# Reordering the openings of the second and third stage of a four-part transformer kernel

**Profiler page.** One profiled execution on the slowest core, in us unless ns is written; L12 is line 12 of the kernel. 1 busy time (PEld: TensorE's weight loads), 2 busy tenths in 40 slices (PEclk: granted clock), 3 DMA queues, 4 the chain that ended last, 5 costly groups with the idle time before them and its releaser, 6 DMA issues. The chain is left out here.

```text
span 4299.3 us, 62553 instructions
## 1 busy us (share of the span) xinstructions
PE 4074.6 (95%) x19148; PEld 2240.2 (52%) x19148; DVE 2495.8 (58%) x6112; ACT 1872.9 (44%) x4055; POOL 321.2 (7%) x225
## 2 busy tenths in 40 slices
PE   7999999999999999999995899995799999999998
PEld 3555555555555555555553445443455555555554
DVE  3644635526446265363554788885566666666665
ACT  2423424324244243342433777773355445554554
POOL 0000000000000000000001122222300000000000
PEclk9999999999999999999997999997899999999998
DMA  5103122041131310312203010113211011110110
GB/s 145 58 27 96 43 74 63 21 115 36 38 91 36 91 47 31 105 36 64 65 8 113 20 37 29 37 34 105 78 37 34 27 36 35 36 34 27 36 35 10
DMA packets 150608, 224.98 MB, mean 52 GB/s; under 512 B 8522, under 2 KB 77770, under 8 KB 149761
## 3 DMA queue, kind: packets, MB, share of 16 engines
q1 hardware_dynamic: 150401, 222.43, 17.1%
HBM read 178.96 MB, written 43.45 MB: 52 GB/s over the span
## 5 line engine op out<-in xcount | busy, mean ns | idle before, releaser
L796 PE MATMUL a_pj<-a_xT,a_wqo 128*128 128x400 f32 x1024 | 362.6, 506 | 6.3 <-issue 5.6
L832 PE MATMUL a_pj<-a_wv,a_cT 128*121 128x512 f32 x768 | 360.8, 592 | 0.0
L832 PE MATMUL a_pj<-a_wk,a_cT 128*121 128x512 f32 x768 | 353.7, 595 | 0.9 <-DVE a_cT L517 0.9
L2151 PE MATMUL c_pj<-c_wvT,c_cT 128*121 128x512 f32 x768 | 352.2, 594 | 0.0
L900 PE MATMUL a_pj<-a_qo,a_wqo 128*128 128x400 f32 x1024 | 350.0, 500 | 0.7 <-DVE a_qo L601 0.7
L1465 PE MATMUL b_o<-b_w_out,b_hT 128*128 128x512 f32 x800 | 348.9, 594 | 0.0
L1138 ACT ACTIVATE b_sgn<-b_w_raw,b_nt 128x2048 bf16<-128x2048 f32 x150 | 300.3, 2002 | 108.9 <-DVE b_nt L1267 67.1
L2148 PE MATMUL c_pj<-c_cT,c_wkT 128*128 128x361 f32 x1024 | 343.5, 474 | 0.0
L356 ACT ACTIVATE a_qo<-a_pj,a_bqw,a_qw 128x400 f32<-128x400 f32 x128 | 87.6, 684 | 502.9 <-PE a_pj L796 502.9
L1789 ACT ACTIVATE c_p<-c_p,c_low 100x361 f32<-100x361 f32 x512 | 301.6, 592 | 5.7 <-DVE c_low L2029 5.3
L342 ACT COPY a_pT<-a_tb 121x384 f32<-121x384 f32 x256 | 122.5, 479 | 412.7 <-PE a_tb L876 411.2
(11 more groups left out here) (260 smaller groups left out, 6298.2 us busy)
## 6 DMA issues: line engine op xcount, KB each, us to landing
a_wqo<-in_L_xattn_Wq_dram SPq DMA_DIRECT2D x32, 1024.0 KB, 5.2
a_wqo<-in_L_xattn_Wo_dram SPq DMA_DIRECT2D x32, 1024.0 KB, 5.5
ctxT<-a_cT SPq DMA_DIRECT2D x32, 726.0 KB, 4.0
c_cT<-ctxT SPq DMA_DIRECT2D x32, 726.0 KB, 5.1
a_c_in<-in_ctx_dram SPq DMA_DIRECT2D x32, 484.0 KB
c_f_in<-in_L_ffn_factors_dram SPq DMA_DIRECT2D x8, 1024.0 KB, 5.3
a_c_in<-in_ctx_dram SPq DMA_DIRECT2D x32, 238.0 KB
a_x_in<-in_x_dram SPq DMA_DIRECT2D x8, 800.0 KB
```

The costliest lines, as they stand in the source:

```text
L796: last = nc.tensor.matmul(pj_bank(part, u)[:, 0:GT], wq_set(h // 4)[:, c, h % 4 * HD:(h % 4 + 1) * HD], xT[:, c, :], start=c == 0, stop=c ...
L832: last = nc.tensor.matmul(out, cT[:, jn % 2, c, e * EW:(e + 1) * EW], w[:, c, :], start=c == 0, stop=c == DC - 1)
L2151: last = nc.tensor.matmul(out[0:EW, :], cT[:, kc, c, i * EW:(i + 1) * EW], wvT[:, c, :], start=c == 0, stop=c == DC - 1)
```

**Timings so far.**

| what | us |
|---|---|
| median of three runs | 4300.1 (4295.57 to 4300.18) |
| the profiled execution, its time / its span | 4301.11 / 4299.3 |
| PE / DVE / ACT / POOL busy over the span | 4074.6 / 2495.8 / 1872.9 / 321.2 |
| mean granted clock of PE, of full speed | 0.979 |
| second stage, opening 2286 to 2370: PE / DVE / ACT busy of 84; clock | 29.6 / 45.8 / 36.2; 0.58 |
| third stage, opening 2992 to 3019: PE / DVE busy of 27; clock | 12.5 / 20.2; 0.60 |
| third stage, opening 3019 to 3057: PE / DVE / POOL busy of 38; clock | 20.0 / 18.7 / 29.6; 0.69 |
| POOL's factor sums, first start to last end | 3009.95 to 3048.8 |
| wk: its DMA issued / landed after | 2977.5 / 7.8 |

**Task.**

```python
def ternary_quant(W):
    scale = jnp.mean(jnp.abs(W))                       # over the whole matrix
    return jnp.clip(jnp.round(W / (scale + 1e-08)), -1.0, 1.0) * scale

# second part, x_flat: 3200 x 512, N = 2048
z = x_flat @ ternary_quant(W_syn).T + b_syn            # W_syn: 2048 x 512
thresh = jax.lax.top_k(z, k)[0][:, -1:]                # k = 204
hidden = jnp.where(z >= thresh, jax.nn.relu(z), 0.0)
out = layernorm(x + hidden @ ternary_quant(W_out).T + b_out)

# third part: q and output in 8-bit integers, k and v in float
s = max(rowmax(abs(w)) / 127, 1e-8); qw = clip(round(w / s), -127, 127)   # wq, wo; the same for x by token
q = (qx @ qw.T) * (sx * sw) + bq;  k = cond @ wk.T + bk;  v = cond @ wv.T + bv
# attention with 16 heads, then the output product in integers; fourth part: x + sum over 8 factors
```

**Change tried.** Second stage: W_out gets four buffers of its own (`h`, `hT`, `below` and a new `v_raw`), and its load no longer waits for W_syn's. The tokens of tile 0 are loaded first and normalised first. Each chunk of W_syn is turned as it becomes ternary, and the product with the chunk before follows it. W_out's sums of absolute values are spread from the opening into tile 0; its scale, comparisons and turning stand within tile 0, after the fifth trial. POOL's comparison goes back to DVE. Third stage: each weight has a semaphore of its own, the loads are in the order bk, wk, tokens, wq, context, wv, wo; PE turns wk, then computes two keys, turns wv, computes values and a key, and so on; DVE normalises the tokens ahead of the integer weights; ACT evicts all turned weights.

```diff
@@ second stage
+        v_raw = sb("v_raw", [P, N])
+        raw = [[w_raw[:, c * CW:(c + 1) * CW] for c in range(WCH)], [h[:], hT[:].rearrange("p n q -> p (n q)"), below[:], v_raw[:]]]
 (sync)
+            sp.dma_start(x_in[:], x1_t[0]).then_inc(x_ld, 16)
             for c in range(WCH):
                 ... # W_syn, chunk c
-            sp.dma_start(x_in[:], x1_t[0]).then_inc(x_ld, 16)
+            sp.wait_ge(xn_set, 1)
+            sp.dma_start(x_in[:], x1_t[1]).then_inc(x_ld, 16)
             ... # four vectors
             for c in range(WCH):
-                sp.wait_ge(tern_set, c + 1)
-                sp.dma_start(chunk(w_raw, c), W_out[c * P:(c + 1) * P, :]).then_inc(w_ld[c], 16)
+                sp.dma_start(raw[1][c], W_out[c * P:(c + 1) * P, :]).then_inc(wo_ld, 16)
             sp.dma_start(x_res[:], x1_t[0]).then_inc(r_ld, 16)
-            sp.wait_ge(xn_set, 1)
-            sp.dma_start(x_in[:], x1_t[1]).then_inc(x_ld, 16)
 (gpsimd)
-                nc.gpsimd.tensor_scalar(chunk(neg, c), chunk(w_raw, c), neg_thr_w[:, w:w + 1], None, ALU.is_lt).then_inc(last_neg_set, 1)
 (scalar)
-            weight_sums(0)
-            evict_weights(0)
...
             ln_root(0)
             high_half(0)
+            for c in range(WCH):
+                weight_sum(0, c)
             ln_root(1)
-            weight_sums(1)
+            for c in range(WCH - 1):
+                evict_weights(0, c)
+            weight_sum(1, 0)
+            evict_weights(0, WCH - 1)
             high_half(1)
-            evict_weights(1)
+            weight_sum(1, 1)
             z_root(0)
             def tile(t, k, prev, prev2, more_z, more_ln):
                 evaluate(t, k, 0)
+                if not prev:
+                    weight_sum(1, 2)
                 evaluate(t, k, 1)
+                if not prev:
+                    weight_sum(1, 3)
...
                 if more_z:
                     z_root(t + 1)
+                if not prev:
+                    for c in range(WCH):
+                        evict_weights(1, c)
 (vector)
             norm_first(1)
+            weight_scale(0)
+            ternary(0, 0)
             norm_rest(1)
-            ternary(1)
+            for c in range(1, WCH):
+                ternary(0, c)
...
                 next_try(t, 4)
+                if not prev:
+                    weight_scale(1)
+                    for c in range(WCH):
+                        ternary(1, c)
 (tensor)
             turn(0)
-            for n in range(ZB):
-                hidden_in(0, n)
+            weight_total(0)
+            for c in range(WCH):
+                turn_weights(0, c)
+                if c:
+                    pe.wait_ge(wt_free, c * 4)
+                    hidden_in(0, c - 1)
+            pe.wait_ge(wt_free, NC_)
+            hidden_in(0, ZB - 1)
             turn(1)
-            turn_weights(1)
@@ third stage
+WEIGHTS = (1, 2, 0, 3)
 def order_c(part):
-        todo += [("qT", -1), ("q", -1), ("qq", -1)]
-        todo += [("K", -1, 0), ("K", -1, 1), ("V", -1, 0), ("K", -1, 2), ("V", -1, 1)]
+        todo += [("w", 1), ("K", -1, 0), ("K", -1, 1), ("w", 2), ("V", -1, 0), ("K", -1, 2), ("V", -1, 1)]
+        todo += [("w", 0), ("sw", -1), ("qT", -1), ("w", 3), ("q", -1), ("qq", -1)]
 (scalar)
             ln_root(0)
+            evict_weight(1)
+            act.wait_ge(b_ld, 16)
+            evict_key(0, 0, -1, 0)
+            evict_key(0, 0, -1, 1)
+            evict_weight(2)
+            evict_key(0, 0, -1, 2)
+            evict_weight(0)
             evict_queries(0, 0, -1)
+            evict_weight(3)
 (vector)
             query_scale(0)
             query_ints(0)
+            weight_ints(0, w_raw[0])
+            weight_ints(1, w_raw[3])
+            dve.wait_ge(v_ld, 64)
+            evict_value(0, 0, -1, 0, 0)
+            evict_value(0, 0, -1, 1, 0)
+            row_scales()
             norm_first(1, 1, 0)
             query_row(0, 0, -1, 0)
             evict_query(0, 0, -1, 0)
-            evict_value(0, 0, -1, 0, 0)
-            evict_value(0, 0, -1, 1, 0)
```

More of the change, by code:

```diff
@@ L989, in phase_b @@
         w_ld = [sem(f"w_ld{c}") for c in range(WCH)]
-        v_ld, made, const = sem("v_ld"), sem("made"), sem("const")
+        wo_ld, v_ld, made, const = sem("wo_ld"), sem("v_ld"), sem("made"), sem("const")
         asum_set, tot_full, scale_set, thr_set = sem("asum_set"), sem("tot_full"), sem("scale_set"), sem("thr_set")
-        neg_set, last_neg_set, tern_set, wt_full, wt_free = (sem(n) for n in ("neg_set", "last_neg_set", "tern_set", "wt_full", "wt_free"))
+        neg_set, tern_set, wt_full, wt_free = (sem(n) for n in ("neg_set", "tern_set", "wt_full", "wt_free"))
         x_ld, r_ld, y_st = sem("x_ld"), sem("r_ld"), sem("y_st")
@@ L1025, in _ @@
             rows = N // WCH
+            sp.dma_start(x_in[:], x1_t[0]).then_inc(x_ld, 16)
             for c in range(WCH):
-                sp.dma_start(chunk(w_raw, c).rearrange("p (n d) -> p n d", d=D),
+                sp.dma_start(raw[0][c].rearrange("p (n d) -> p n d", d=D),
                              W_syn[c * rows:(c + 1) * rows].rearrange("(n p) d -> p n d", p=P)).then_inc(w_ld[c], 16)
-            sp.dma_start(x_in[:], x1_t[0]).then_inc(x_ld, 16)
+            sp.wait_ge(xn_set, 1)
+            sp.dma_start(x_in[:], x1_t[1]).then_inc(x_ld, 16)
             for dst, src in ((syn_b, b_syn), (out_b, b_out), (gam, gamma), (bet, beta)):
@@ L1093, in _, with weight_sum, evict_weights @@
         def _(act):
[L1094 to L1104, removed]
+            def weight_sum(w, c):
+                if w:
+                    act.wait_ge(wo_ld, 16 * WCH)
+                else:
+                    act.wait_ge(w_ld[c], 16)
+                if w or c:
+                    act.wait_ge(asum_set, w * WCH + c)
+                nc.scalar.activation((sgn_v if w else sgn)[:], raw[w][c], ACT.Abs, accum_out=asum[:, w, c:c + 1]).then_inc(asum_set, 1)
+            def evict_weights(w, c):
+                for n in range(c * 4, c * 4 + 4):
                     act.wait_ge(wt_full, w * NC_ + n + 1)
                     src = tb[n % 2][:].bitcast(BF16)[:, 0:4 * P].rearrange("p (c q) -> p c q", c=4)
-                    c, m = divmod(n, 4)
+                    m = n % 4
                     dst = w_syn[:, :, n * P:(n + 1) * P] if w == 0 else w_out[:, m * 4:(m + 1) * 4, c * P:(c + 1) * P]
@@ L1192, in _, with weight_scale @@
             dve.wait_ge(const, 3)
-            def ternary(w):
+            def weight_scale(w):
                 dve.wait_ge(tot_full, w + 1)
                 nc.vector.tensor_reduce(wsum[:, w:w + 1], ob[:, w * WCH:(w + 1) * WCH], AX.X, ALU.add).then_inc(scale_set, 1)
-                dve.wait_ge(scale_set, 2 * w + 1)
+                dve.wait_ge(scale_set, 3 * w + 1)
                 nc.vector.tensor_scalar(scale[:, w:w + 1], wsum[:, w:w + 1], 1.0 / (N * D), None, ALU.mult).then_inc(scale_set, 1)
-                dve.wait_ge(scale_set, 2 * w + 2)
+                dve.wait_ge(scale_set, 3 * w + 2)
                 nc.vector.tensor_scalar(thr_w[:, w:w + 1], scale[:, w:w + 1], 1e-8, 0.5, ALU.add, ALU.mult).then_inc(thr_set, 1)
@@ L1202, in ternary @@
                 dve.wait_ge(thr_set, WINDOW + 2 * w + 2)
[L1203 to L1215, removed]
+            def ternary(w, c):
+                nc.vector.tensor_scalar(chunk(neg, c), raw[w][c], neg_thr_w[:, w:w + 1], None, ALU.is_lt).then_inc(neg_set, 1)
+                dve.wait_ge(neg_set, w * WCH + c + 1)
+                if w:
+                    dve.wait_ge(wt_full, (c + 1) * NC_ // WCH)
+                nc.vector.scalar_tensor_tensor(chunk(tern, c), raw[w][c], thr_w[:, w:w + 1], chunk(neg, c), ALU.is_gt,
+                                               ALU.subtract).then_inc(tern_set, 1)
             def norm_first(t):
@@ L1352, in _ @@
             norm_first(1)
+            weight_scale(0)
+            ternary(0, 0)
             norm_rest(1)
-            ternary(1)
-            nc.vector.tensor_scalar(z_scale[:], scale[:, 0:1], 1.0 / UP, None, ALU.mult).then_inc(thr_set, 1)
-            dve.wait_ge(thr_set, WINDOW + 5)
+            for c in range(1, WCH):
+                ternary(0, c)
+            nc.vector.tensor_scalar(z_scale[:], scale[:, 0:1], 1.0 / UP, None, ALU.mult).then_inc(scale_set, 1)
+            dve.wait_ge(scale_set, 3)
             dve.wait_ge(v_ld, 64)
-            dve.wait_ge(tern_set, 2 * WCH)
             for n in range(ZB):
@@ L1410, in _, with weight_total, turn_weights @@
             pe.wait_ge(const, 3)
-            def turn_weights(w):
+            def weight_total(w):
                 pe.wait_ge(asum_set, (w + 1) * WCH)
                 nc.tensor.matmul(ob[:, w * WCH:(w + 1) * WCH], ones[:], asum[:, w, :], start=True, stop=True).then_inc(tot_full, 1)
-                for n in range(NC_):
+            def turn_weights(w, c):
+                pe.wait_ge(tern_set, w * WCH + c + 1)
+                for m in range(4):
+                    n = c * 4 + m
```

(113 more changed lines are left out.)

**Forecast.** PE, busy nearly without a gap outside the openings, was taken as the bound, so only the second and third stages' openings count: 4300 - 6 - 24 = 4270 us, 8 times in 10 between 4257 and 4284.

**Outcome.** Run time went down by 0.97%.

The changed kernel takes 4257.85 us (median of four runs, 4252.01 to 4258.52) against 4298.5 us for the kernel before, timed on the same chip: a ratio of 0.9903, 95% interval 0.9886 to 0.992, or 41 us less. The profiled execution took 4257.73 us, with a span of 4255.9 us against 4299.3 us.

A forecast was written before the change was run, and what follows sets the result against it.

The forecast's parts named there:

- Third stage: forecast 24 us net: Third stage's opening: first scores at 3024 to 3028, some 30 us earlier, less 6 us lost in the first sequence.
- its two terms: Third stage: first scores some 30 us earlier; 6 us lost in the first sequence, now beside POOL's factor sums.
- four such stalls: First sequence of third stage: four half-microsecond DVE operations slowed beside POOL's sums (one took 4.25 us), partly hidden, 6 us lost.
- Second stage: forecast 6 us net: Second stage's opening: first trial of tile 0 24 us earlier, less 3 us for sums and 15.3 us of DVE work.
- the term that was sized wrongly: Second stage, from W_syn's last comparison (about 2328) to the first trial (2346): last turn, evictions, products, sum, root; 18 us.
- The payback in tile 0: Tile 0, second stage: W_out's inserted sums and comparisons give back 3 and 15.3 us of the 24 won.
- Two sums between trials: Tile 0: two sums of W_out, some 2.1 us each, show with about 1.5 us each.
- the scale and comparisons: Tile 0: four pairs of comparisons, 1.29 + 2.35 us each, and 0.7 us for the scale keep DVE 15.3 us.
- The forecast's case for a slower kernel: Tile 0 costs 10 us more than saved, POOL's stalls eat the third stage's 30 plus 5: 4310 us; slower: chance 0.02.

**Why the time fell by 41 us where 30 were forecast.**

The main cause of the outcome: idle time of PE at the openings of two stages, where it waited for loads, for DVE and for ACT, became shorter, and PE, busy without a gap in the steady tiles, kept what it won. Two kernels with one opening changed each show it: with the second stage's alone the kernel took 14.8 us less, with the third's alone 23.3 us.

**Third stage: forecast 24 us net, by the trace 25.6. Right in mechanism; its two terms were both too small.** The forecast put the first scores some 30 us earlier and took 6 us back. Measured from the start of the stage, they came 37 us earlier (42.2 us after it instead of 79.3), and 11.6 us went back in the first sequence (56.1 us from the first scores to the first turn of an output, instead of 44.5). The errors of the two terms, 7 and 5.6 us, nearly cancel, so the closeness of 24 and 25.6 is luck. With POOL's factor sums cut short in both kernels (all but the first addition over 8 elements of each partition only) the way to the first scores takes 68.7 and 41.9 us, and the part behind it 44.5 us in both. So 26.8 us are the reordering itself: keys and values run on PE while DVE makes the integer weights, and PE starts when wk has landed instead of wo, 6.6 us after the start of the stage instead of 14.6. What the overlap and what the order of the loads would bring alone was not tried. Another 10.6 us were stalls of DVE beside POOL's sums on the tokens' path, which the new order avoids; but it starts the first sequence right under the same sums and pays 11.6 us there. Avoiding POOL thus brought nothing on balance. The forecast counted four such stalls as partly hidden; three came, 2.80, 3.14 and 4.60 us for operations of half a microsecond, and DVE's next copy out of PSUM, which PE waited for, stood in the queue behind them.

**Second stage: forecast 6 us net, measured 14 to 16. This is the step that failed.** With this stage alone changed the kernel took 14.8 us less; in the changed kernel 13.8 us were won up to the first product with W_out and 16.2 at the end of the stage. The forecast put the first trial of tile 0 at 2346 us, 24 us earlier than before: it allowed 18 us behind W_syn's last comparison, at 2328, for the last turn and evictions, one or two products, one sum and the root. The comparison ended at 2328.0, but the trial began 10.4 us behind it, at 2338.5, 31.9 us earlier than before. So the term that was sized wrongly is this work, by 7.6 us. In the trace the last evictions end 4.3 us behind the comparison, although one of W_out's sums stands ahead of them; the last two products and the turn of the next tokens take 3.3 us more, at the full clock; a cast, a second sum of 2.1 us and the root take the last 2.9. The forecast named no prices for the single items, so which of them it had too dear stays open. Putting the products behind the turns is not enough to explain it: with all four products there the first trial came 15.0 us behind the last comparison, still less than 18, at 2344.6, and the kernel took 4264.8 us instead of 4257.9.

**The payback in tile 0: forecast 18.3 us, measured 18.0.** From the first trial to the first product with W_out it took 33.0 us before and 51.0 after. Two sums between trials showed with 1.3 us each (forecast 1.5), and the scale and comparisons kept DVE 15.0 us (forecast 15.3). They hold up a chain in which ACT and DVE wait for each other, so hardly anything of them hides; W_out's turns and evictions run beneath the comparisons. With W_out's work put back ahead of tile 0 the first trial came 23.5 us later, but that product only 5.4 us, and the kernel took 4263.7 us. So "W_out is turned within tile 0" brings 5 us. Products between the turns bring another 5: with them behind the turns the first product with W_out came 4.9 us later. The rest of the 13.8 us won up to that product, 3 to 4 us, lies in what else changed there. The traces show one part of it: POOL's help. While POOL made one comparison beside DVE, one of DVE's took 5.69 instead of 2.35 us. In the kernel before:

```profile
2311.55 6.53 POOL L1067 TENSOR_SCALAR b_neg<-b_w_raw,b_neg_thr_w 128x2048 bf16<-128x2048 f32 x1 [16.00 <-DVE b_neg_thr_w L1201]
...
2312.80 5.69 DVE L1212 SCALAR_TENSOR_TENSOR b_tern<-b_w_raw,b_thr_w,b_neg 128x2048 bf16<-128x2048 f32 x1
```

All of W_out's comparisons took 17.4 us with POOL's help and 14.4 without. For W_syn it was 16.4 and 14.4, but there the gain does not show at the end: the comparisons began 1.3 us later and the second tile's tokens were normalised between them, so the last one ends at 2328 in both kernels. No run changed this alone.

**A term that the forecast had not: the stage's tail.** Between the first product with W_out and the end of the stage the changed kernel won 2.4 us more (571.5 us instead of 573.9), at unchanged code. The last two products with W_out took 13.90 us each instead of 14.71 and 14.56; the mean granted clock was 1.00 over them (2919 to 2953), and 0.91 and 0.95 before (2933 to 2954, 2954 to 2969). This gain does not follow from the second stage's change alone. It came again with POOL's factor sums cut short (571.6 us), but not with only the second stage changed, nor with W_out's work put back, nor with the products behind the turns (573.9 to 574.0 us). Why the clock differs there stays open.

The forecast's case for a slower kernel, 4310 us, had tile 0 and POOL eat the gain. They took 18 and 11.6 us, less than the openings gave.

**What to carry to other kernels.**

Where PE is busy without a gap in the steady part, what is taken from an opening is kept, and openings of separate stages add up: 14.8 and 23.3 us alone, 40.6 together. Price work by the chain it lies on, item by item: inserted into a loop where two engines wait for each other it costs nearly its full length (18 us for 19 us of W_out's sums and comparisons), while products put between turns that wait for another engine cost next to nothing and keep PE's clock up. When a path is moved earlier, look at what then runs beside it: here as much as was won by leaving POOL's sums was paid again under them.

**What the runs showed of the hardware.**

Some DVE operations are held by a POOL operation that is already running, about until it ends, however short they are themselves: 4.60 us for one that takes 0.43 us alone, while POOL's additions of 128x2048 floats (4.5 us each) ran back to back. In the kernel after it began at 3018.83, soon after the second of two additions that took 9.17 us together from 3013.97 on, and it lasted as long as that addition. It works the other way too: an addition of POOL's that takes 1.27 us elsewhere took 3.38 us from 2325.80 on, beside a comparison of DVE's that had begun at 2325.69 and took its usual 2.35 us; with POOL's factor sums cut short the addition came first (2325.83 against 2325.84), took 1.26 us, and the comparison took 3.40.

```profile
2325.80 3.38 POOL L1071 TENSOR_TENSOR b_xb<-b_x_res,b_bet 128x512 f32<-128x512 f32 x1 [30.80 <-DMA b_x_res<-x]
```

Not every DVE operation is held. One that read PSUM, a copy, took 0.46 us at 3023.80, inside another pair of additions that began at 3023.71, and a reduction over 100x512 floats in SBUF took its usual 0.68 us at 3012.40, inside the pair that ran from 3004.22 to 3013.41:

```profile
3012.40 0.68 DVE L1923 TENSOR_REDUCE c_x_max<-c_xn 100x1 f32<-100x512 f32 x1
```

The Trainium skill, "GPSIMD Engine Reference", section "Key points", says that GpSimd shares its SBUF interfaces with VectorE, with contention for DVE instructions in a 2-port perf mode or with two SBUF inputs. The comparison with two SBUF inputs agrees (5.69 instead of 2.35 us). The held ones with one input (2.80 to 4.60 us instead of about half a microsecond) agree if they ran in such a mode, which the profile does not name; alone they take 0.43 to 0.55 us, the reduction over as many elements 0.68.
